# Attention context of two heads in one group of four products per key block, with four transposed-probability buffers

## The chip, the cores and the metric

The kernel runs on one core of one Trainium2 chip. The metric is the device time of one execution in microseconds. One profiled execution of the kernel before stands beside its timed runs.

## What is computed

One transformer layer for 16 samples of 512 positions and 256 features: a modulated layer norm, attention with 16 heads of 16 features and relative position terms, a residual, and a mixture of 32 experts with 8 active ones. Only attention is touched:

```python
Q, K, V = _heads(x @ Wq.T + bq), _heads(x @ Wk.T + bk), _heads(x @ Wv.T + bv)
scores = jnp.einsum('bhqd,bhkd->bhqk', Q, K) * scale
c2p = take_along_axis(einsum('bhqd,shd->bhqs', Q, pos_key) * scale, rel_pos, -1)
p2c = take_along_axis(einsum('bhkd,shd->bhks', K, pos_query) * scale, p2c_pos, -1)
scores = scores + c2p + swapaxes(p2c, -1, -2)
probs = jax.nn.softmax(scores, axis=-1)
ctx = jnp.einsum('bhqk,bhkd->bhqd', probs, V)
```

## The kernel before

`build_attention` (line 590) runs after the projections and ahead of the experts. It walks 16 samples (the loop `turns`), in each 16 heads, and in each head four tiles of 128 queries: 64 tiles a sample, 1024 in all. Every engine has a program of its own, in a fixed order, and they meet at counting semaphores.

**TensorE**, step k (line 942). `score` of tile t = k + LEAD: one or two products of queries with keys (L911, L913), then two or three transposes that add the sheared position table PS (L917). `turn` of tile tr = k + TLEAD: four transposes of the exponentials (L926). In two of four steps `generate` (L897) makes half of the position tables of the head four ahead. Last the context (L961): key block k % 4 of the head whose tile k belongs to, as two fp32 products (w = 0, 1) of 256 queries each, beside one another in two groups of 32 columns of the array. An even head takes column groups 0 and 32, an odd head 64 and 96. Each product is two instructions in the trace.

**VectorE**: `bias` (L858) adds the sheared table CS, scales and takes the maximum; `c_copy` (L847) fetches generated tables out of PSUM; every eighth step one copy takes a pair of heads' context to `cx` (L885).

**ScalarE**: `exp` (L814), `p_copy` (L807), and `copy` (L822), which takes the transposed exponentials to `probsT`. There are two such buffers, one for each head of a pair; `copy` waits until the head two before has been summed.

**GpSimd**: `fix` (L787, L792) corrects the generated tables of each head, C first, then P.

**SyncE** issues every transfer of this stage, on one queue. After four heads' writes and three heads' shears ahead of the loop, head n of the loop is this (line 737):

```python
sp.wait_ge(scored, at(it * TILES + TT * (n + 1)))
load_head(it, n + LOAD)
shear(it, n + SHEAR)      # waits for the write of that head
write(it, n + AHEAD)      # waits for GpSimd's fix
```

SHEAR is 3 and AHEAD is 4. So `shear` of head n + 3 (six reads out of the scratch tensors scrC and scrP, L715 and L721) waits for the landing of `write` of the same head (two writes of 512 KB, L701), which was issued at the end of the pass before. At n = 3 and n = 11 a store of context (L727) and a load of values (L690) come in after `write`. TensorE's `score` waits for the shear of PS at each head's first tile, VectorE's `bias` for the shear of CS.

LEAD is 6 and TLEAD is 4, so `score` runs two tiles ahead of `turn`, and `turn` four ahead of the context.

Of the kernel before, what the change touches and what calls it, by code (L numbers as in the profile page):

```python
# [28 lines left out]
P = 128  # L29
# [560 lines left out]
def build_attention(nc, d):  # L590
# [7 lines left out]
    with ExitStack() as ctx:  # L598
# [5 lines left out]
        LOAD = 6  # L604
        AHEAD = 4
        SHEAR = 3
        LEAD, TLEAD = TT + 2, TT
        ident = sb("at_ident", [P, P])
        tri = sb("at_tri", [P, 2, P])
        tri_val = sb("at_tri_val", [P, 2, TT - 1, P])  # L610
# [7 lines left out]
        PS = [sb(f"at_PS{i}", [P, TT, T]) for i in range(NB)]  # L618
        scores = [sb(f"at_scores{i}", [P, T]) for i in range(2)]
        probs = [sb(f"at_probs{i}", [P, T]) for i in range(2)]  # L620
        probsT = [sb(f"at_probsT{i}", [P, TT, T]) for i in range(2)]
        negmax = sb("at_negmax", [P, TT])
        cx = [sb(f"at_cx{u}", [P, PAIRS // 2, 2 * P]) for u in range(2)]
        b_C, b_P = ps("at_bC"), ps("at_bP")
# [40 lines left out]
                yield k, t, k + TLEAD, g // TT + AHEAD, g % TT if g % TT < 2 else None  # L665


        before = {TT - 1: (0, AHEAD, 0), TT: (0, AHEAD, 1)}

        @block.sync  # L670
        def _(sp):
# [129 lines left out]
        @block.scalar  # L801
        def _(act):
            def p_copy(it, n, half):
                act.wait_ge(p_made, at(it * 2 * H + 2 * n + half + 1))
                if half == 0:
                    act.wait_ge(written[1][n % NB], dma_at(use(it, n, NB)))
                nc.scalar.activation(genP[n % NB][:, 2 * half:2 * half + 2, :],  # L807
                                     b_P[:, :].rearrange("p (a s) -> p a s", a=2), ACT.Copy).then_inc(p_out, 1)

            def exp(it, t):  # L810
                n, qb = t // TT, t % TT
                act.wait_ge(biased, at(it * TILES + t + 1))
                act.wait_ge(turned, at(it * TILES + t - 1))
                nc.scalar.activation(probs[t % 2][:, :], scores[t % 2][:, :], ACT.Exp,  # L814
                                     bias=negmax[:, qb:qb + 1], scale=-1.0).then_inc(exped, 1)

            def copy(it, tr):
                n, qb = tr // TT, tr % TT
                act.wait_ge(turned, at(it * TILES + tr + 1))
                if qb == 0:  # L820
                    act.wait_ge(summed, at(it * TILES + TT * (n - 1)))
                nc.scalar.activation(probsT[n % 2][:, :, qb * P:(qb + 1) * P], b_T[tr % 2][:, :]  # L822
                                     .rearrange("p (k q) -> p k q", q=P), ACT.Copy).then_inc(copied, 1)

            for n in range(AHEAD):
                for half in range(2):
                    p_copy(0, n, half)
            for t in range(LEAD):
                exp(0, t)
                if t in before:  # L830
                    p_copy(*before[t])
                if t >= 2:
                    copy(0, t - 2)
            with turns(act) as it:
                for k, t, tr, g, half in steps():
                    exp(it, t)
                    if half is not None:
                        p_copy(it, g, half)
                    copy(it, tr)

        @block.vector
        def _(dve):
            def c_copy(it, n, half):
                dve.wait_ge(c_made, at(it * 2 * H + 2 * n + half + 1))
                if half == 0:
                    dve.wait_ge(written[0][n % NB], dma_at(use(it, n, NB)))
                nc.vector.tensor_copy(genC[n % NB][:, 2 * half:2 * half + 2, :],  # L847
                                      b_C[:, :].rearrange("p (a s) -> p a s", a=2)).then_inc(c_out, 1)

            def bias(it, t):  # L850
                n, qb = t // TT, t % TT
                dve.wait_ge(scored, at(it * TILES + t + 1))
                dve.wait_ge(exped, at(it * TILES + t - 1))
                if qb == 0:
                    dve.wait_ge(sheared[0][n % NB], dma_at(PIECES * (use(it, n, NB) + 1)))
                dve.sem_inc(settled, 1)

                nc.vector.tensor_tensor_reduce(  # L858
                    out=scores[t % 2][:, :], in0=b_S[t % 2][:, :], in1=CS[n % NB][:, qb, :],
                    scale=-SCALE, scalar=BIG, op0=ALU.add, op1=ALU.min,  # L860
                    accum_out=negmax[:, qb:qb + 1]).then_inc(biased, 1)

            for u in range(2):
                nc.vector.memset(b_X[u][:, :], 0.0).then_inc(x_cleared, 1)
            dve.wait_ge(zeroed, 1)
            for n in range(AHEAD):
                for half in range(2):
                    c_copy(0, n, half)
            for t in range(LEAD):
                bias(0, t)  # L870
                if t in before:
                    c_copy(*before[t])
            with turns(dve) as it:
                for k, t, tr, g, half in steps():
                    bias(it, t)
                    if half is not None:
                        c_copy(it, g, half)
                    if k % (2 * TT) == 2 * TT - 1:

                        pair = k // (2 * TT)  # L880
                        u, g = pair // (PAIRS // 2), pair % (PAIRS // 2)
                        dve.wait_ge(summed, at(it * TILES + k + 1))
                        if g == 0:
                            dve.wait_ge(ctx_out[u], dma_at(STORES * (it + u)))
                        nc.vector.tensor_copy(cx[u][:, g, :], b_X[pair % 2][:, 0:2 * P]).then_inc(paired, 1)  # L885

        @block.tensor
        def _(pe):
# [52 lines left out]
            with turns(pe) as it:  # L941
                for k, t, tr, g, half in steps():
                    score(it, t)
                    turn(it, tr)
                    if half is not None:
                        generate(it, g, half)
                    n, kb = k // TT, k % TT
                    if kb == 0:
                        pe.wait_ge(copied, at(it * TILES + k + TT))
                    pair = n // 2  # L950
                    u, g = pair // (PAIRS // 2), pair % (PAIRS // 2)
                    if k % (2 * TT) == 0:
                        pe.wait_ge(paired, at(it * PAIRS + pair - 1))
                        if g == 0:
                            pe.wait_ge(val_in[u], dma_at(it + 1))

                    h = n % 2
                    rows = DKS if h else 32
                    for w in range(2):
                        r = 64 * h + 32 * w  # L960
                        mm = nc.tensor.matmul(b_X[pair % 2][r:r + rows, 0:2 * P],  # L961
                                              val[u][:, g, kb, DKS * h:DKS * h + rows],
                                              probsT[h][:, kb, w * 2 * P:(w + 1) * 2 * P],
                                              start=kb == 0, stop=kb == TT - 1)
                    mm.then_inc(summed, 1)


def build_post(nc, d):

# [1267 lines left out]
```

## Time and profile before

| | before |
|---|---|
| median of 3 runs | 4916.29 us (4904.07 to 4924.08) |
| profiled execution | 4899.27 us, its span 4897.1 us |
| span busy: PE, DVE, ACT, POOL | 79%, 56%, 49%, 47% |
| time of DMA packets on the one hardware queue | 73.0% of 16 engines' span |
| attention's loop, about | 440 to 2793 us of the span |

The page gives busy time by engine, and the span in 40 slices of 122 us. Nineteen slices, 4 to 22, hold the attention. A slice's digit is its busy share in tenths; the row PEclk is TensorE's granted clock in tenths of 2.4 GHz. Times in the rows below count from the start of the span. SPq is SyncE issuing a transfer. In a timeline, the columns are start, duration, engine, line, operation, output and inputs, shape and count; a bracket gives idle time ahead of it and what ended it.

### The profile page before, as it was taken

The numbers are of one execution on the slowest core, as the hardware profiler recorded it, in microseconds if no ns is written. First come the engines' busy times: TensorE is split into PE (matmuls) and PEld (weight loads), VectorE is DVE, ScalarE is ACT, GpSimd is POOL, SyncE is SP. The second block draws the span as 40 slices with busy tenths as digits, with TensorE's granted clock in tenths as the row PEclk, the third lists the DMA queues.
The fourth block names the chain that finished last, engine by engine and source line by source line (L and its number), as shares of the span: only waits on it lengthen the run. The fifth ranks groups of instructions, "written<-read, shape, count | busy, mean of one in ns | idle before, by whom it ended". The sixth has DMA issues, their size and how long they took to land. (4 is left out here: it accounts for less than half of the span.)

```text
span 4897.1 us, 88649 instructions
## 1 busy us (share of the span) xinstructions
PE 3890.4 (79%) x23281; PEld 2769.1 (57%) x23281; DVE 2726.1 (56%) x6213; ACT 2413.3 (49%) x4369; POOL 2308.9 (47%) x2329
## 2 busy tenths in 40 slices
PE   6685999999999999999999753344359999998343
PEld 4563666665665666566656453333248878777332
DVE  3662444444444444444444455555348888877787
ACT  0342666665666566666666500000047777777110
POOL 0004443343443344334434237777747777777343
PEclk7896999999999999999999855555579999999666
DMA  4698999999999999999999844555678888887777
GB/s 128 225 313 242 266 280 278 275 279 281 274 284 274 273 281 281 272 281 275 274 280 278 264 137 180 187 186 186 259 275 282 277 274 276 272 276 262 291 291 290
DMA packets 830726, 1268.40 MB, mean 259 GB/s; under 512 B 78168, under 2 KB 660217, under 8 KB 821340
## 3 DMA queue, kind: packets, MB, share of 16 engines
q1 hardware_dynamic: 775212, 1099.89, 73.0%
q0 software_dynamic: 55296, 167.85, 8.7%
q10 hardware_dynamic: 176, 0.20, 0.0%
q8 instruction: 15, 0.25, 0.0%
q14 instruction: 27, 0.22, 0.0%
HBM read 689.50 MB, written 578.14 MB: 259 GB/s over the span
## 5 line engine op out<-in xcount | busy, mean ns | idle before, releaser
L858 DVE CUSTOM_DVE_ANT_0 at_scores<-at_bS,at_CS 128x512 f32<-128x512 f32 x1030 | 712.4, 692 | 1219.6 <-PE at_bS L917 1217.2
L814 ACT ACTIVATE at_probs<-at_scores,at_negmax 128x512 f32<-128x512 f32 x1030 | 744.2, 722 | 876.4 <-DVE at_negmax L858 872.3
L787 POOL TENSOR_TENSOR at_tri_val<-at_tri,at_genC 128x384 f32<-128x384 f32 x260 | 216.5, 833 | 1392.6 <-DVE at_genC L847 1392.4
L1654 POOL DMA_INDIRECT yk<-sx_y,sx_ids x640 | 666.6, 1042 | 300.4 <-issue 222.9
L961 PE MATMUL at_bX<-at_probsT,at_val 128*32 128x256 f32 (+1 forms) x4096 | 650.0, 396 | 4.6 <-ACT at_probsT L822 3.4
L926 PE MATMUL at_bT<-at_ident,at_probs 128*128 128x128 f32 x4112 | 633.3, 278 | 0.0
L822 ACT ACTIVATE at_probsT<-at_bT 128x512 f32<-128x512 f32 x1028 | 598.8, 582 | 0.0
L1201 POOL DMA_INDIRECT rows<-po_hrow,po_idx x512 | 510.9, 998 | 154.4 <-issue 152.6
L917 PE MATMUL at_bS<-at_ident,at_PS 128*128 128x128 f32 x2575 | 520.5, 301 | 0.0
L926 PEld LDWEIGHTS at_bT<-at_ident,at_probs 128*128 128x128 f32 x4112 | 495.4, 144 | 0.4 <-issue 0.4
L913 PE MATMUL at_bS<-at_st 48*128 48x512 f32 (+3 forms) x1030 | 364.2, 354 | 47.8 <-DMA at_PS<-scrP 47.3
L847 DVE COPY at_genC<-at_bC 128x512 f32<-128x512 f32 x522 | 360.4, 690 | 37.2 <-POOL at_cx L775 18.2
L917 PEld LDWEIGHTS at_bS<-at_ident,at_PS 128*128 128x128 f32 x2575 | 269.5, 143 | 186.0 <-issue 119.4
L911 PEld LDWEIGHTS at_bS<-at_st 64*128 64x128 f32 x772 | 145.1, 188 | 335.4 <-issue 215.6
L807 ACT ACTIVATE at_genP<-at_bP 128x512 f32<-128x512 f32 x522 | 301.7, 578 | 53.0 <-PE at_bP L897 52.9
L1821 PE MATMUL sx_px<-sx_ident,sx_xr 128*128 128x128 f32 x1296 | 186.6, 283 | 147.7 <-DMA sx_xr<-rows 123.1
L897 PE MATMUL at_bC<-at_tab,at_st 64*128 64x256 f32 x1044 | 267.6, 337 | 45.0 <-DMA at_st<-stack 40.7
L911 PE MATMUL at_bS<-at_st 64*128 64x128 f32 (+2 forms) x772 | 302.8, 392 | 0.0
L1529 PE MATMUL po_ph<-po_ident,po_hn 128*128 128x128 f32 x128 | 31.5, 427 | 329.2 <-DVE po_hn L1364 329.2
L913 PEld LDWEIGHTS at_bS<-at_st 48*128 48x128 f32 x1030 | 197.7, 192 | 159.3 <-issue 143.1
L792 POOL TENSOR_TENSOR at_genP<-at_genP,at_tri_val 128x384 f32<-128x384 f32 x260 | 260.1, 1000 | 20.4
L792 POOL TENSOR_TENSOR at_genC<-at_genC,at_tri_val 128x384 f32<-128x384 f32 x260 | 259.6, 998 | 20.4
(282 smaller groups left out, 7448.9 us busy)
## 6 DMA issues: line engine op xcount, KB each, us to landing
scrC<-at_genC SPq DMA_DIRECT2D x260, 512.0 KB, 4.9
scrP<-at_genP SPq DMA_DIRECT2D x260, 512.0 KB, 5.7
sx_xr<-rows SPq DMA_DIRECT2D x164, 640.0 KB
at_CS<-scrC SPq DMA_DIRECT2D x518, 160.0 KB, 3.1
at_PS<-scrP SPq DMA_DIRECT2D x518, 160.0 KB, 3.8
fi_yk<-yk SPq DMA_DIRECT2D x18, 4096.0 KB, 13.1
at_CS<-scrC SPq DMA_DIRECT2D x259, 256.0 KB, 3.5
at_PS<-scrP SPq DMA_DIRECT2D x259, 256.0 KB, 4.3
```

The lines of the kernel that those rows point to most:

```text
L792: nc.gpsimd.tensor_tensor(gen[:, r, cols], gen[:, r, cols], tri_val[:, k, :, :], ALU.add).then_inc(fixed, 1)
L814: nc.scalar.activation(probs[t % 2][:, :], scores[t % 2][:, :], ACT.Exp, bias=negmax[:, qb:qb + 1], scale=-1.0).then_inc(exped, 1)
L822: nc.scalar.activation(probsT[n % 2][:, :, qb * P:(qb + 1) * P], b_T[tr % 2][:, :] .rearrange("p (k q) -> p k q", q=P), ACT.Copy).then_inc ...
L847: nc.vector.tensor_copy(genC[n % NB][:, 2 * half:2 * half + 2, :], b_C[:, :].rearrange("p (a s) -> p a s", a=2)).then_inc(c_out, 1)
L858: nc.vector.tensor_tensor_reduce(out=scores[t % 2][:, :], in0=b_S[t % 2][:, :], in1=CS[n % NB][:, qb, :], scale=-SCALE, scalar=BIG, op0=AL ...
L911: nc.tensor.matmul(b_S[t % 2][:, 0:qb * P], st[u][left, 0, q], st[u][left, 1, 0:qb * P], start=True, stop=True, skip_group_check=True)
L913: nc.tensor.matmul(b_S[t % 2][:, qb * P:T], st[u][right, 0, q], st[u][right, 1, qb * P:T], start=qb == 0, stop=True, skip_group_check=True)
L917: mm = nc.tensor.matmul(b_S[t % 2][:, kb * P:(kb + 1) * P], PS[n % NB][:, kb, q], ident[:, :], start=False, stop=True, is_transpose=True, ...
L926: mm = nc.tensor.transpose(b_T[tr % 2][:, kb * P:(kb + 1) * P], probs[tr % 2][:, kb * P:(kb + 1) * P], ident[:, :])
L961: mm = nc.tensor.matmul(b_X[pair % 2][r:r + rows, 0:2 * P], val[u][:, g, kb, DKS * h:DKS * h + rows], probsT[h][:, kb, w * 2 * P:(w + 1) * ...
L1201: nc.gpsimd.indirect_dma_start(d["rows"], bass.IndirectOffsetOnAxis(ap=idx[u][:, t, k:k + 1], axis=0), hrow[u][:, t, :], None).then_inc(sc ...
L1654: nc.gpsimd.indirect_dma_start(d["yk"], bass.IndirectOffsetOnAxis(ap=ids[j][:, t:t + 1], axis=0), y[j][:, t, :], None).then_inc(added[j % ...
```

## The change

The context of an even step k (k % 2 == 0) is now that of both heads of a pair for key block k % 8 / 2: four products behind one another, into column groups 0, 32, 64 and 96. Odd steps have none. The second head's exponentials must exist at the pair's first context, so LEAD goes from 6 to 10 and TLEAD from 4 to 8: `score` stays two tiles ahead of `turn`, and `turn` is eight ahead of the context. `probsT` gets four buffers (16 KB more on each partition); `copy` waits for the pair before. `summed` counts key blocks of a pair. The prologue scores ten tiles in place of six, with four half-generations in place of two.

```diff
-        LEAD, TLEAD = TT + 2, TT
+        LEAD, TLEAD = 2 * TT + 2, 2 * TT
-        probsT = [sb(f"at_probsT{i}", [P, TT, T]) for i in range(2)]
+        probsT = [sb(f"at_probsT{i}", [P, TT, T]) for i in range(4)]
-        before = {TT - 1: (0, AHEAD, 0), TT: (0, AHEAD, 1)}
+        before = {n * TT + TT - 1 + half: (0, n + AHEAD, half) for n in range(2) for half in range(2)}
                 if qb == 0:
-                    act.wait_ge(summed, at(it * TILES + TT * (n - 1)))
-                nc.scalar.activation(probsT[n % 2][:, :, qb * P:(qb + 1) * P], b_T[tr % 2][:, :]
+                    act.wait_ge(summed, at((it * PAIRS + n // 2 - 1) * TT))
+                nc.scalar.activation(probsT[n % 4][:, :, qb * P:(qb + 1) * P], b_T[tr % 2][:, :]
-                        dve.wait_ge(summed, at(it * TILES + k + 1))
+                        dve.wait_ge(summed, at((it * PAIRS + pair + 1) * TT))
-                    n, kb = k // TT, k % TT
-                    if kb == 0:
-                        pe.wait_ge(copied, at(it * TILES + k + TT))
-                    pair = n // 2
-                    u, g = pair // (PAIRS // 2), pair % (PAIRS // 2)
-                    if k % (2 * TT) == 0:
-                        pe.wait_ge(paired, at(it * PAIRS + pair - 1))
-                        if g == 0:
-                            pe.wait_ge(val_in[u], dma_at(it + 1))
-
-                    h = n % 2
-                    rows = DKS if h else 32
-                    for w in range(2):
-                        r = 64 * h + 32 * w
-                        mm = nc.tensor.matmul(b_X[pair % 2][r:r + rows, 0:2 * P],
-                                              val[u][:, g, kb, DKS * h:DKS * h + rows],
-                                              probsT[h][:, kb, w * 2 * P:(w + 1) * 2 * P],
-                                              start=kb == 0, stop=kb == TT - 1)
-                    mm.then_inc(summed, 1)
+                    if k % 2 == 0:
+                        pair, kb = k // (2 * TT), k % (2 * TT) // 2
+                        u, g = pair // (PAIRS // 2), pair % (PAIRS // 2)
+                        if kb == 0:
+                            pe.wait_ge(copied, at(it * TILES + k + 2 * TT))
+                            pe.wait_ge(paired, at(it * PAIRS + pair - 1))
+                            if g == 0:
+                                pe.wait_ge(val_in[u], dma_at(it + 1))
+                        for h in range(2):
+                            rows = DKS if h else 32
+                            for w in range(2):
+                                r = 64 * h + 32 * w
+                                mm = nc.tensor.matmul(b_X[pair % 2][r:r + rows, 0:2 * P],
+                                                      val[u][:, g, kb, DKS * h:DKS * h + rows],
+                                                      probsT[2 * (pair % 2) + h][:, kb, w * 2 * P:(w + 1) * 2 * P],
+                                                      start=kb == 0, stop=kb == TT - 1)
+                        mm.then_inc(summed, 1)
```

## Rows read from the trace of the kernel before

**Rows 1.** The page, part 1: busy time by engine over the span.
```profile
PE 3890.4 (79%) x23281; PEld 2769.1 (57%) x23281; DVE 2726.1 (56%) x6213; ACT 2413.3 (49%) x4369; POOL 2308.9 (47%) x2329
```

**Rows 2.** One 500 us stretch of the attention: busy us by engine, clock, DMA share, GB/s.
```profile
1000.00:1500.00 500.00, 493.64 (x3124) 304.89 (x3123) 237.47 (x575) 317.65 (x549) 198.16 (x219) 0.97 0.95 279
```

**Rows 3.** Timeline of TensorE, one head at the full clock.
```profile
1999.12 0.49 PE L913 MATMUL at_bS<-at_st 48*128 48x512 f32 x1
...
2002.94 0.61 PE L961 MATMUL at_bX<-at_probsT,at_val 128*17 128x256 f32 x4
2003.48 0.39 PE L911 MATMUL at_bS<-at_st 64*128 64x256 f32 x1
...
2007.89 0.49 PE L913 MATMUL at_bS<-at_st 48*128 48x512 f32 x1
```

**Rows 4.** Timeline of SyncE's issues; an L715 of at_CS opens each head's shears.
```profile
467.00 1.23 SPq L715 DMA_DIRECT2D at_CS<-scrC  x2
...
574.58 1.24 SPq L715 DMA_DIRECT2D at_CS<-scrC  x2
...
2003.71 0.36 SPq L701 DMA_DIRECT2D scrC<-at_genC  x1
...
2009.02 1.23 SPq L715 DMA_DIRECT2D at_CS<-scrC  x2
...
2698.96 1.23 SPq L715 DMA_DIRECT2D at_CS<-scrC  x2
...
2761.21 1.24 SPq L715 DMA_DIRECT2D at_CS<-scrC  x2
...
2771.44 1.23 SPq L715 DMA_DIRECT2D at_CS<-scrC  x2
```

**Rows 5.** DMA issues by line, 574 to 2771.5 us: count, KB, median us to landing.
```profile
scrC<-at_genC SPq DMA_DIRECT2D x240, 512.0 KB, 4.9
...
at_PS<-scrP SPq DMA_DIRECT2D x240, 256.0 KB, 4.3
```

**Rows 6.** SyncE's waits, 500 to 2700 us: us in total, times, longest.
```profile
SPq L709 <- DMA scrC<-at_genC: 331.6, 145, 3.5
...
SPq L701 <- POOL at_genP L792: 20.1, 21, 1.4
SPq L701 <- POOL at_genC L792: 16.9, 23, 1.5
SPq L684 <- PE at_bS L917: 14.7, 18, 3.5
```

**Rows 7.** TensorE's waits for other work, 500 to 2700 us, same columns.
```profile
PE at_bS L913 <- DMA at_PS<-scrP: 31.8, 33, 2.7
...
PEld at_bX L961 <- ACT at_probsT L822: 19.6, 117, 0.2
```

**Rows 8.** Timeline of TensorE around times of the lower clock.
```profile
437.86 0.79 PE L913 MATMUL at_bS<-at_st 48*128 48x512 f32 x1 [15.52 <-DMA at_PS<-scrP]
...
455.25 1.07 PE L961 MATMUL at_bX<-at_probsT,at_val 128*32 128x256 f32 x4
...
646.48 0.49 PE L913 MATMUL at_bS<-at_st 48*128 48x512 f32 x1 [1.45 <-DMA at_PS<-scrP]
...
648.66 1.04 PE L961 MATMUL at_bX<-at_probsT,at_val 128*17 128x256 f32 x4
...
1160.76 0.47 PE L911 MATMUL at_bS<-at_st 64*128 64x128 f32 x1
...
1176.33 0.47 PE L911 MATMUL at_bS<-at_st 64*128 64x128 f32 x1
```

**Rows 9.** SyncE's timeline at the end of the attention; L1102 opens the next stage.
```profile
2792.56 0.60 SPq L721 DMA_DIRECT2D at_PS<-scrP  x1
...
2794.45 1.27 SPq L727 DMA_DIRECT2D ctxd<-at_cx  x1
2803.19 1.28 SPq L1102 DMA_DIRECT2D po_ctx<-ctxd  x2
```

## The prediction

> **What bounds the kernel now.** I read the page first: TensorE is the busiest engine [rows 1]. That would make it the bound, and a change that shortens its work a clear gain. The split by stage shows a second candidate: in the attention TensorE is busy 493.6 of 500 us, but the 16 DMA engines are busy 0.95 of the time as well [rows 2]. So the question is which of the two waits for the other, and busy shares can't answer it.
>
> The timeline of TensorE gives its own pace. Where nothing holds it, one head takes 2007.89 - 1999.12 = 8.77 us [rows 3]. The timeline of SyncE gives the pace of the transfers. From the shear at 574.58 to the one at 2771.44 there are 240 heads [rows 4, 5], so 2196.86 / 240 = 9.15 us a head. The transfers are the slower by 0.38 us. Within a group of eight heads, seven passes take (2761.21 - 2698.96) / 7 = 8.89 us and the pass with the context store and the value load 10.23 us [rows 4].
>
> Who waits, then? SyncE waits at least 331.6 us of 2200 for its own writes to land, but 14.7 us for TensorE and 37.0 us for GpSimd's tables, which come from TensorE's products [rows 6]. One pass is a closed loop: the shear's six issues, then the write (issued 2003.71), whose landing takes 4.9 us in the median [rows 5], and only then the next head's shear (2009.02) [rows 4]. No engine but SyncE and the DMA engines is in it. TensorE in turn waits 33 times, up to 2.7 us, for the sheared table [rows 7]. It is almost always busy only because its own pace is within 4% of the loop's. The loop of write, landing and shear is the bound, and TensorE lies just under it.
>
> **The change part by part.**
>
> *Context.* One step's products, from their start to the next score, take 2003.48 - 2002.94 = 0.54 us [rows 3]. Two products of a step lie in two column groups in that time. If four do so too, a head has two such stretches in place of four: 2 x 0.54 = 1.08 us less, and TensorE's head goes from 8.77 to about 7.7 us, for 256 heads 276 us of its own time. None of it is on the path that sets the end while the loop takes 9.15 us: TensorE will wait about 1.45 us at each head's first tile for the shear instead. What is late next is what is late now, the landing of the write.
>
> *What a faster TensorE still gives.* It can only take away SyncE's waits for TensorE and GpSimd: at most 14.7 + 37.0 = 52 us, at least nothing [rows 6]. Seven undisturbed passes take 8.89 us, against (8 x 9.15 - 10.23) / 7 = 9.00 on average; 0.11 x 7/8 x 240 = 23 us lies between them [rows 4]. Part of that spread is the landing itself, so I take half: **-12 us**.
>
> *Start.* From 467.00 to 574.58 eleven passes take 9.78 us each, since TensorE started late at the lower clock and SyncE caught up with it [rows 4, 8]. At 9.15 that would be 6.9 us less. Against it, the prologue runs ten tiles without context, and the fast clock may come later. I take **-5 us**, between -7 and +5.
>
> *End.* The scores run four tiles further ahead, so the last context needs the head whose shear is issued last, at 2792.56, while before it needed the one before [rows 9]. It lands about 4.3 us later [rows 5], at 2796.9. Then come a step with generation and context (a quarter of 8.77 us [rows 3] and somewhat more, so 2.4), a last score and the copy of the pair, by estimate 2.3 us: the context store goes out near 2801.6 in place of 2794.45. Before, it took 8.74 us to the next stage, behind two writes [rows 9]; now those have landed, so I count about 6. **+5 us**, between 0 and +9.
>
> *Waits that move.* The pair's first context waits for the copy of the tile just turned one step before, as it did; now this comes once in eight steps. It costs 19.6 us today at 0.2 us each [rows 7], and the step ahead of it loses 0.54 us of cover; 128 pairs x 0.6 us = 77 us of TensorE time, all inside the 1.45 us that each head has spare. Behind the wait are queued the next score and the next generation; VectorE has work from the score before. `copy`'s own wait is for a pair summed more than a step earlier, and SyncE's waits for `paired` come with the scores at least 7 tiles past them: nothing. The larger `probsT` moves no data.
>
> *Clock.* TensorE will idle at every head. In this trace a wait of 1.45 us at 646.48 was followed by the lower clock: four context instructions at 648.66 took 1.04 us, as at 1.2 GHz in 455.25 (1.07), where 2002.94 shows 0.61 [rows 3, 8]. A head then takes 1176.33 - 1160.76 = 15.57 us [rows 8]; less two context stretches of about 1.0 us it will be 13.6, which is 4.4 us over the loop. Some of that is covered. SyncE's shear may be issued as soon as the head three before is scored, two heads of 9.15 us ahead of its use, and takes 0.9 for the load, 3.9 to issue and 4.3 to land: 18.3 - 9.1 = about 9 us of cover, or two heads at the lower clock. Short stretches cost nothing; I put **+4 us** for longer ones, between 0 and the price of the rival below.
>
> The sum against the profiled execution (4897.1 us of span and 2.2 around it): 4899.3 - 12 - 5 + 5 + 4 = 4891.3, 8 us less. That execution lies 17.0 us under the median of the runs shown, so on the median: 4916.3 - 8 = **4908 us**.
>
> **The rivals.**
>
> *The loop follows TensorE.* If the 9.15 us are a common pace that TensorE sets, the whole 276 us come: about 4640 us. For it: TensorE's share is 98.7% [rows 2]. Against it: at least 332 us of waits for landings to 52 us for others [rows 6]. A tenth, with part of the gain counted in.
>
> *The clock stays low (slower).* Its place is TensorE's queue in the attention, its price 4.4 us for each head at 1.2 GHz beyond the 9 us of cover, and it decides from stretches of about 28 us on. For it: from 437.86 to 455.25 TensorE worked at 1.2 GHz with scores, transposes and generation, and the faster clock came only behind the first context products; in 1160 to 1176 a whole head went by at the lower clock though TensorE never stopped [rows 8]. The change halves the time in context products and adds a wait to each head. Against it: a TensorE that is behind doesn't wait, and the lapses of this trace ended by themselves, with the clock 0.97 over 500 us [rows 2]. With 30 heads beyond cover 132 us: about 5045 us; with all of them it would be past 6000.
>
> *Four don't run side by side (slower).* If each of the eight passes had to wait for the one before, at about 0.21 us of streaming (0.54 us hold two passes and a start), a stretch would take some 1.8 us; two of them 3.6 in place of 2.2 us, TensorE's head 10.2 us, 1.0 over the loop: 256 us, some 5170. The 0.54 us for two groups speak against it [rows 3]. The Trainium skill, "TensorE: Matmul & The Clock Gate", Part 3, says that a load of weights overlaps running products only when the row groups differ; here all four use all 128 rows, so by that rule this rival would hold. The row shows two groups with the same rows sharing 0.54 us, so the trace doesn't bear the rule out for column groups. If four groups run as two pairs, TensorE keeps 8.77 us, and the time is that of the kernel before.
>
> **How the numbers follow.** The forecast has 0.66, the loop that follows 0.10, the low clock 0.20, products one behind another 0.04. Around the forecast alone I expect 4870 to 4945. The range reaches down to 4865 and up to 5070, so that it takes in the low clock at 30 heads; the fast rival and the last one stay outside, with a part of the low clock's tail. About 0.5%, 25 us, is what a measurement of this kernel can tell from no change. Of the forecast 0.12 lies past -0.5% and 0.06 past +0.5%. Faster: 0.12 + 0.10 = 0.22. Slower: 0.06 + 0.20 + 0.04 = 0.30, of which I take 0.03 back for low clocks that stay under 25 us: 0.27. Same: 0.51.
>
> **What would show it.** In the profile after: context groups of eight instructions in about 0.6 us, half as many; TensorE's busy share in the attention down to about 0.87; waits of `score` for the sheared PS at nearly each head, 250 to 350 us in total; SyncE's passes still 9.1 us; its waits for TensorE near zero; more and shorter stretches at 1.2 GHz. I am wrong if SyncE's passes fall under 8.9 us (the loop followed), if context groups last over 1 us (no fourfold overlap), or if SyncE's wait for `scored` grows past 50 us (TensorE at the lower clock became the bound).

## The result: slower by 1.1%, and the profile after

The kernel after takes 4964.2 us in the median of four runs, the kernel before 4912.0 us in four runs beside it: a ratio of 1.0107, with a 95% interval of 1.0074 to 1.0139. The forecast was 4908 us and most likely no difference that can be told. The time lies inside the range given, but the change is slower by more than 0.5%, which the forecast held for less likely than no change.

The page of the profiled execution after answers to [rows 1]; with 4976.4 us it lies 12 us over the median of its kernel, while that of before lies 13 under the median here:

```profile
span 4974.6 us, 88897 instructions
PE 3798.4 (76%) x23322; PEld 2833.7 (57%) x23322; DVE 2722.4 (55%) x6223; ACT 2412.2 (48%) x4379; POOL 2313.3 (47%) x2329
...
PEclk7896888888888888888888855565579999999666
...
q8 instruction: 151, 2.47, 0.2%
...
L913 PE MATMUL at_bS<-at_st 48*128 48x512 f32 (+3 forms) x1034 | 389.3, 376 | 161.7 <-DMA at_PS<-scrP 160.8
L959 PE MATMUL at_bX<-at_probsT,at_val 128*32 128x256 f32 (+1 forms) x4096 | 369.3, 439 | 53.6 <-ACT at_probsT L822 53.5
```

TensorE has less to do, by 92 us of busy time, and the context (L959) waits 53.5 us for the copy, where 77 were costed. One line looks like nothing and is the answer: the queue that fetches instructions carried 151 packets. In the page of the kernel before the same line reads:

```profile
q8 instruction: 15, 0.25, 0.0%
```

The stretch from 1000 to 1500 us after answers to [rows 2] (columns: stretch, its length, busy time of TensorE, weight loads, VectorE, ScalarE and GpSimd, granted clock, DMA share, GB/s):

```profile
1000.00:1500.00 500.00, 454.69 (x3026) 305.22 (x3026) 228.35 (x557) 306.46 (x532) 192.88 (x214) 0.87 0.92 271
```

TensorE is no longer full, but the DMA engines are less full too, 0.92 for 0.95 and 271 GB/s for 279. Whoever sets the pace in the attention got slower. The waits from 500 to 2700 us, SyncE's first and then TensorE's, answer to [rows 6, 7] (line, what is waited for: us in total, times, longest):

```profile
SPq L709 <- DMA scrC<-at_genC: 339.2, 140, 4.8
SPq L715 <- DMA scrC<-at_genC: 224.6, 73, 4.9
SPq L715 <- DVE at_negmax L858: 34.1, 71, 0.6
SPq L701 <- POOL at_genC L792: 9.8, 32, 0.4
SPq L701 <- POOL at_genP L792: 5.2, 12, 1.1
...
PE at_bS L913 <- DMA at_PS<-scrP: 136.2, 96, 3.6
PE at_bX L959 <- ACT at_probsT L822: 47.8, 90, 0.7
```

SyncE's wait for TensorE is gone and that for GpSimd fell from 37.0 to 15.0 us. TensorE's own waits grew, that for the shear from 31.8 to 136.2 us, as a faster TensorE behind the same loop must. But none of the waits of SyncE, which sets the pace, grew by more than 12 us. Yet, taken from the starts of the content table's shears, 230 passes last 9.412 us each, against 9.158 before. What grew is in no list of waits. It is in the timeline of SyncE's issues, which answers to [rows 4] (start, duration, line, transfer, number of issues joined):

```profile
2004.85 1.23 SPq L715 DMA_DIRECT2D at_CS<-scrC  x2
2006.12 0.60 SPq L721 DMA_DIRECT2D at_CS<-scrC  x1
...
2014.04 2.09 SPq L715 DMA_DIRECT2D at_CS<-scrC  x2
2016.18 0.59 SPq L721 DMA_DIRECT2D at_CS<-scrC  x1
```

The same two issues take 1.23 us in one pass and 2.09 us in the next. In the 3 us from 2014.0 the DMA view (queue: packets, MB, share) has a packet of instructions:

```profile
q8 instruction: 1, 0.02, 2.6%
```

From 600 to 2600 us I counted in the trace the single shear issues over 0.75 us: 90, against 4 before; what they take beyond the usual 0.59 us adds up to 61.8 us. 86 of the 90 start within 2 us of one of 120 packets of instructions, each of which lasts 1.10 us in the mean; before, that stretch has no such packet. The passes themselves show it: of 172 passes away from the context store and the value load, the 66 with a long shear issue last 9.53 us in the mean and the 106 without one 9.00; before, such passes last 8.91. Over the 258 passes 0.254 us each make 66 us. (The two profiled spans are 77.5 us apart: 62.7 up to the last shear, 4.0 in the end of the attention, and 10.8 in the later stages. Those stages vary by as much among the runs below, whether their passes are long or not: from their first issue to the end they take 2093.5 to 2111.1 us. The medians are 52 us apart.)

Where do the packets come from? TensorE's attention loop runs its body once for each sample, that is for 16 heads, and in both kernels the body holds 2006 recorded instructions, so it isn't the body that grew. 120 packets in 2000 us are 9 in each run through the loop's body of 16 x 9.41 = 150.6 us: eight steps of some 240 recorded instructions, and a short one of some 60 where the loop returns to its start. The prologue ahead of the loop has 242 recorded instructions of TensorE for 148 before (the longer lead adds four scores, four turns and two half-generations). That is what moved the loop in its code. The theory: lying over nine blocks of 256, it is fetched again each time through, and most of the fetches hold up one of SyncE's DMA issues.

### The profile page after: what moved, and what is told of

Read it like the earlier page. It is cut to its first block and busy times, and to the rows that moved or that the text cites. A ratio compares the mean times of both kernels' runs of the same rounds, so it can differ in the third digit from the quotient of the medians.

```text
span 4974.6 us, 88897 instructions
## 1 busy us (share of the span) xinstructions
PE 3798.4 (76%) x23322; PEld 2833.7 (57%) x23322; DVE 2722.4 (55%) x6223; ACT 2412.2 (48%) x4379; POOL 2313.3 (47%) x2329
## 5 line engine op out<-in xcount | busy, mean ns | idle before, releaser
L926 PE MATMUL at_bT<-at_ident,at_probs 128*128 128x128 f32 x4128 | 699.5, 298 | 0.0
L917 PE MATMUL at_bS<-at_ident,at_PS 128*128 128x128 f32 x2585 | 567.1, 323 | 0.0
L926 PEld LDWEIGHTS at_bT<-at_ident,at_probs 128*128 128x128 f32 x4128 | 552.9, 156 | 0.7 <-issue 0.4
L913 PE MATMUL at_bS<-at_st 48*128 48x512 f32 (+3 forms) x1034 | 389.3, 376 | 161.7 <-DMA at_PS<-scrP 160.8
L959 PE MATMUL at_bX<-at_probsT,at_val 128*32 128x256 f32 (+1 forms) x4096 | 369.3, 439 | 53.6 <-ACT at_probsT L822 53.5
L917 PEld LDWEIGHTS at_bS<-at_ident,at_PS 128*128 128x128 f32 x2585 | 293.0, 154 | 189.4 <-issue 115.8
L911 PEld LDWEIGHTS at_bS<-at_st 64*128 64x128 f32 x775 | 158.4, 204 | 317.8 <-issue 229.9
L911 PE MATMUL at_bS<-at_st 64*128 64x128 f32 (+2 forms) x775 | 325.1, 420 | 6.9 <-DVE at_negmax L858 3.5
L913 PEld LDWEIGHTS at_bS<-at_st 48*128 48x128 f32 x1034 | 217.1, 210 | 186.7 <-issue 144.4
L897 PE MATMUL at_bC<-at_tab,at_st 64*128 64x256 f32 x1048 | 278.4, 348 | 48.0 <-DMA at_st<-stack 44.1
```

Source lines behind the costliest of these rows:

```text
L911: nc.tensor.matmul(b_S[t % 2][:, 0:qb * P], st[u][left, 0, q], st[u][left, 1, 0:qb * P], start=True, stop=True, skip_group_check=True)
L913: nc.tensor.matmul(b_S[t % 2][:, qb * P:T], st[u][right, 0, q], st[u][right, 1, qb * P:T], start=qb == 0, stop=True, skip_group_check=True)
L917: mm = nc.tensor.matmul(b_S[t % 2][:, kb * P:(kb + 1) * P], PS[n % NB][:, kb, q], ident[:, :], start=False, stop=True, is_transpose=True, ...
L926: mm = nc.tensor.transpose(b_T[tr % 2][:, kb * P:(kb + 1) * P], probs[tr % 2][:, kb * P:(kb + 1) * P], ident[:, :])
L959: mm = nc.tensor.matmul(b_X[pair % 2][r:r + rows, 0:2 * P], val[u][:, g, kb, DKS * h:DKS * h + rows], probsT[2 * (pair % 2) + h][:, kb, w ...
```

## The experiments

Each row is the median of several runs with the kernel before run on the same chip; a ratio is to that. Passes are means over the same 230 heads of each trace. The three light kernels leave out part of the transfers, so their output isn't the reference's.

| kernel | us | ratio, 95% interval | pass, us | packets of instructions |
|---|---|---|---|---|
| after | 4964.2 | 1.0107, 1.0074 to 1.0139 | 9.41 | 151 |
| after, loop at slot 0 | 4908.8 | 0.9987, 0.9965 to 1.0010 | 9.15 | 16 |
| after, slot 20 | 4908.8 | 0.9997, 0.9983 to 1.0011 | 9.15 | 16 |
| after, slot 60 | 4971.5 | 1.0111, 1.0075 to 1.0148 | 9.38 | 151 |
| before, slot 100 | 4974.5 | 1.0120, 1.0064 to 1.0177 | 9.39 | 150 |
| before, write first, slot 0 | 4811.1 | 0.9785, 0.9733 to 0.9838 | 8.78 | 16 |
| after, write first, slot 0 | 4772.6 | 0.9696, 0.9646 to 0.9746 | 8.62 | 16 |
| before, tables in turn, slot 0 | 4809.0 | 0.9782, 0.9758 to 0.9806 | 8.78 | 16 |
| after, tables in turn, slot 0 | 4643.1 | 0.9439, 0.9415 to 0.9463 | 8.06 | 16 |
| after, tables in turn, slot 100 | 4691.5 | 0.9550, 0.9521 to 0.9578 | 8.29 | 151 |
| before, light, slot 0 | 4804.7 | 0.9787, 0.9756 to 0.9819 | 8.78 | 16 |
| after, light, slot 0 | 4536.4 | 0.9226, 0.9204 to 0.9248 | 7.68 | 16 |
| after, light, slot 100 | 4538.9 | 0.9253, 0.9226 to 0.9281 | 7.70 | 151 |

### The loop at another place in its code

A loop can be told at which slot of a block of 256 instructions its first one stands; what lies between is filled up. Nothing else of the kernel changes.

```diff
-        def turns(eng):
-            return nc.Fori(0, TURNS, engines=[eng.engine], hint_back_edge=True)
+        def turns(eng, head_slot=None):
+            return nc.Fori(0, TURNS, engines=[eng.engine], hint_back_edge=True, head_slot=head_slot)
...
-            with turns(pe) as it:
+            with turns(pe, {pe.engine: 0}) as it:
```

> The changed kernel, with the first instruction of TensorE's attention loop placed at the start of a block of 256 instructions; the same work in the same order. Fetch theory: the changed kernel's TensorE loop (2006 recorded instructions a pass) now lies across nine blocks of 16 KB where it lay across eight before, because the prologue grew by 94 instructions; it is fetched anew in every pass (151 packets of 16 KB on queue q8 against 15), and each fetch holds up SyncE's transfers by about 0.7 us in every second head. Then q8 falls back to about 15 packets, SyncE's passes from 9.41 to 9.15 us, and the time to about 4900 us, 0.985 to 0.99 of the changed kernel and within 0.5% of before. Clock theory: the slowdown comes from TensorE's waits at each head and the lower clock behind them (0.87 against 0.97 in the attention); then nothing changes: about 4964 us, clock 0.87, passes 9.4 us.

Measured: 4908.8 us, no difference to the kernel before that can be told, and 55 us under the kernel after as it was. The edit's logic costs nothing; the loss is the place of the loop. In the same stretch as above (window view):

```profile
1000.00:1500.00 500.00, 460.08 (x3107) 308.01 (x3105) 234.91 (x573) 315.59 (x548) 196.23 (x217) 0.89 0.94 279
```

The 279 GB/s of [rows 2] are back, with TensorE at 0.92 of the time. The long issues fell to 6 from 600 to 2600 us, with no packet of instructions among them.

The other way round, the kernel before with its loop moved to slot 100:

```diff
-            with turns(pe) as it:
+            with turns(pe, {pe.engine: 100}) as it:
```

> The kernel before, with the first instruction of TensorE's attention loop at instruction 100 of a block of 256; nothing else is changed. Fetch theory: the loop of 2006 instructions then lies across nine blocks, q8 shows about 150 packets, SyncE's passes take 9.3 to 9.45 us in place of 9.15, and the kernel is 50 to 75 us slower than before (4962 to 4987 us), though TensorE's products are the old ones and its clock stays 0.96 to 0.98 or little less. Clock theory: no difference, 4912 us.

Measured: 4974.5 us, 1.2% slower, with nothing of the change in it. Its page has

```profile
q8 instruction: 150, 2.46, 0.2%
```

and from 600 to 2600 us 70 long issues, 63 of them within 2 us of a packet. So the effect doesn't need the change; it needs the place.

Is it the block's edge, or the number of blocks? Two more places for the kernel after, slots 20 and 60:

```diff
-            with turns(pe, {pe.engine: 0}) as it:
+            with turns(pe, {pe.engine: 20}) as it:
```

> The kernel after with the first instruction of TensorE's attention loop at slot 20 of a block of 256. The trace has 2006 TensorE instructions a pass, so 20 + 2006 = 2026 end within eight blocks (2048). If the number of blocks decides: instruction fetches only in the first pass (about 16 packets), 4909 us as at slot 0. If only a loop that starts on a block's edge is spared: about 150 packets and 4964 us.

> The kernel after with the loop's first instruction at slot 60: 60 + 2006 = 2066 reach 18 instructions into a ninth block. If the number of blocks decides: every pass is fetched again, about 150 packets, SyncE's passes 9.4 us and about 4964 us, though only a few instructions lie past the eighth block. If a few instructions too many cost only their own fetch (one packet a pass, about 30 in all): about 4915 us.

Measured: 4908.8 and 4971.5 us. Slot 20 isn't an edge and is spared; slot 60 reaches 18 recorded instructions into a ninth block and pays for all nine each time through. (The trace may not record every instruction; that slot 20 is spared and slot 60 pays puts the loop's real length between 1989 and 2028.) The number of blocks decides, and there is no half price: the page has

```profile
q8 instruction: 16, 0.26, 0.0%
```

for slot 20 and 151 for slot 60, and the trace of slot 60 has 84 long issues, 81 of them by a packet.

### The order of SyncE's loop

Now the claim that the loop of write, landing and shear bounds both kernels. If it does, putting other issues between a write and the shear that reads it must help. First, the write ahead of the shear, with TensorE's loop at slot 0:

```diff
-                    shear(it, n + SHEAR)
                     write(it, n + AHEAD)
+                    shear(it, n + SHEAR)
```

> The kernel before (loop head at the start of a block), with one edit in SyncE's loop: the write of head n + 4 is issued ahead of the shear of head n + 3, so that the write a shear waits for is a whole pass old. Loop theory (the pass is bound by write, landing, shear in a row, not by the DMA engines' rate): SyncE's waits for landings vanish, the pass falls to TensorE's own 8.77 us, and the time falls by 0.38 x 250 = 95 us to about 4817 us (4800 to 4840). Rate theory (16 engines busy 0.95 of the time are full): at most 10 us.

Measured: 4811.1 us, and TensorE busy 498.8 of 500 us. The loop was the bound, by 2.2%, and TensorE is the next one: 8.78 us a head, where the prediction read 8.77 from the timeline. (This trace has 246 shear issues over 0.75 us from 600 to 2600 us and not one packet of instructions there: a fetch isn't the only thing that makes an issue long, and the count speaks for fetches only beside a run in the same order, as above.)

> The changed kernel with the same edit of SyncE's loop and the loop head at the start of a block. Loop theory: with the landing out of the pass the next bound is TensorE at 7.4 to 7.95 us a head (mean 7.66) or the transfers' own rate: 2.41 MB a head at the 380 GB/s of undisturbed stretches is 6.4 us, with reads at 250 GB/s some 7.8 us. So 7.7 to 8.1 us a head, 250 x (9.15 - 7.9) = 310 us less than before: about 4600 us (4540 to 4680); the context in one group of four is then worth about 200 us against the run with the old products. Rate theory: as the changed kernel with its loop at a block's start, about 4900 us.

Measured: 4772.6 us. Faster than the run beside it, but 170 us short of what I expected. SyncE's waits from 500 to 2700 us in it:

```profile
SPq L701 <- POOL at_genP L792: 310.2, 250, 1.4
SPq L701 <- POOL at_genC L792: 258.1, 141, 4.8
```

and the timeline of one pass (GpSimd's four operations and SyncE's write that follows them; in brackets how long the engine stood idle and for whom):

```profile
2004.03 0.83 POOL L787 TENSOR_TENSOR at_tri_val<-at_tri,at_genC 128x384 f32<-128x384 f32 x1 [4.23 <-DVE at_genC L847]
...
2004.94 0.99 POOL L792 TENSOR_TENSOR at_genC<-at_genC,at_tri_val 128x384 f32<-128x384 f32 x1
2005.90 0.83 POOL L787 TENSOR_TENSOR at_tri_val<-at_tri,at_genP 128x384 f32<-128x384 f32 x1
2005.97 0.36 SPq L701 DMA_DIRECT2D scrC<-at_genC  x1
2006.81 1.01 POOL L792 TENSOR_TENSOR at_genP<-at_genP,at_tri_val 128x384 f32<-128x384 f32 x1
2007.84 0.36 SPq L701 DMA_DIRECT2D scrP<-at_genP  x1
2008.31 1.52 SPq L715 DMA_DIRECT2D at_CS<-scrC  x2
```

The write now needs GpSimd's fix of the table of the head just generated (3.79 us from 2004.03 to 2007.82), and the shears, though ready, stand behind it in SyncE's queue. My reading: a new closed round, from TensorE's generation over copy, fix, write and shear to the score two heads later. It stands between the two bounds that I had counted with, and I had looked at neither GpSimd's nor SyncE's queue for it.

If that is so, the shear of a table must not stand behind the fix of the other. The two tables in turn:

```diff
-                for k, (t, src) in enumerate((("scrC", genC), ("scrP", genP))):
+                for k in tables:
+                    t, src = (("scrC", genC), ("scrP", genP))[k]
...
-                    shear(it, n + SHEAR)
-                    write(it, n + AHEAD)
+                    for k in range(2):
+                        shear(it, n + SHEAR, (k,))
+                        write(it, n + AHEAD, (k,))
```

> The kernel before, its TensorE loop at slot 0 of a block of 256 instructions, with SyncE's two tables taken in turn: shear of the content table, write of the content table, shear of the position table, write of the position table. Each write's landing then has a shear and a write of the other table (about 3.6 us) in front of its reader. Theory (SyncE's round of shear, write and landing is what bounds the kernel before): a head falls to what TensorE needs, 8.77 us by the prediction, or to the 8.6 us of the round through GpSimd's fix that write-first showed after the change, whichever is longer, so about 4810 us and TensorE busy over 0.99 of a middle stretch. Rival (the transfers themselves are full, and any order gives the same): about 4910 us.

> The kernel after at slot 0 with the same order of SyncE as in the run beside it. If the fix of a table on GpSimd and its wait on SyncE close a round of about 8.6 us a head whatever the order, the time is that of write-first after the change, 4773 us, within 20. If the position table's write alone was late there, and the two rounds now run beside each other, SyncE has about 7.8 us of issues a head and TensorE 7.7, so 4600 to 4680 us, and the waits for GpSimd's two fixes fall below 250 us each in the 2.2 ms looked at.

Measured: 4809.0 and 4643.1 us. The kernel before stops at TensorE's 8.78 us a head, as in write-first. The kernel after goes on to 8.06 and is 5.6% faster than the kernel before, the best of all that compute the whole thing; 166 us of it come only with the change of the context. Its window and its largest waits of SyncE (lines stand one to three further down: L717 is the shear, L711 its wait for the write, L702 the write):

```profile
1000.00:1500.00 500.00, 476.06 (x3564) 324.27 (x3568) 268.54 (x657) 357.28 (x626) 228.29 (x252) 0.98 1.07 318
```

```profile
SPq L711 <- DMA scrC<-at_genC: 186.2, 142, 1.8
SPq L711 <- DMA scrP<-at_genP: 168.9, 213, 1.2
SPq L717 <- DMA scrC<-at_genC: 129.8, 78, 3.1
...
SPq L702 <- POOL at_genC L795: 14.6, 25, 1.3
```

GpSimd is all but out of it, with 22 us of waits for 568, and the landings are waited for again, at 318 GB/s for 279.

### TensorE alone

To see what the change is worth where nothing but TensorE bounds, both kernels ran with less to transfer: half of each table's write and the two edge pieces of each shear left out, so the output isn't the reference's.

```diff
-        PIECES = 3
+        PIECES = 2
...
-                    sp.dma_start(d[t][i, P:P + size].rearrange("(t p n) -> p t n", p=P, n=PITCH)[:, :, 0:S],
-                                 src[i][:, :, :]).then_inc(written[k][i], 16)
+                    sp.dma_start(d[t][i, P:P + size].rearrange("(t p n) -> p t n", p=P, n=PITCH)[:, 0:2, 0:S],
+                                 src[i][:, 0:2, :]).then_inc(written[k][i], 16)
...
-                    b = dst[i][:, :, :]
-                    sp.dma_start(bass.AP(b.tensor, b.offset, [list(b.ap[0]), [3 * T + 2 * P, 2], [1, EDGE]]),
...
```

> The kernel before at slot 0 with less to transfer, so that TensorE alone is left to bound it: only two of the four query tiles of each table are written, and the two edge pieces of each shear are left out (its output is therefore not the reference's). TensorE does all its work. Expected: a head takes 8.77 us, about 4815 us, TensorE busy over 0.99 of a middle stretch. If TensorE isn't near its bound, the time stays above 4860 us.

> The kernel after at slot 0 with the same cuts as in the run beside it (half of each table's write and the edge pieces of each shear left out, so its output is not the reference's). The prediction put the change at 1.08 us of TensorE a head, 256 heads, so 276 us under the run beside it: about 4540 us, if nothing but TensorE bounds both. If the clock falls once TensorE has idle time, the gain shrinks or turns round: stretches at 1.2 GHz, and a time above 4700 us. If the fixes on GpSimd close the next round, 8.3 to 8.6 us a head and 4700 to 4770 us, with SyncE waiting for GpSimd.

Measured: 4804.7 and 4536.4 us, 268 us apart where 276 were worked out, and passes of 8.78 and 7.68 us. The window view, of before light and then of after light:

```profile
1000.00:1500.00 500.00, 498.89 (x3248) 309.12 (x3248) 246.31 (x597) 330.57 (x570) 206.59 (x228) 1.00 0.60 170
```

```profile
1000.00:1500.00 500.00, 481.98 (x3710) 329.68 (x3710) 279.90 (x685) 370.18 (x651) 236.39 (x262) 1.00 0.69 194
```

The granted clock is 1.00 in both: TensorE's waits for ScalarE's copy, about 0.5 us once a pair, didn't bring it down.

### What a fetch holds up

Slot 100 costs about 60 us where SyncE's loop bounds. What does it cost in the two faster versions of the kernel after?

```diff
-            with turns(pe, {pe.engine: 0}) as it:
+            with turns(pe, {pe.engine: 100}) as it:
```

> The kernel after with SyncE's tables in turn, as in the version at 4643 us, but TensorE's loop at slot 100, so in nine blocks. SyncE issues about 7.8 us a head there against 8.1 a head in the mean, so nearly all of a delayed issue comes on the path: 4643 + about 60 = 4700 us. If the fetches only cost something where SyncE's wait for a landing follows the issue: under 15 us, about 4655.

> The light kernel after (half of each table's write and the edge pieces of each shear left out, so its output is not the reference's), where TensorE alone sets the pace and SyncE has slack, with the loop at slot 100, so in nine blocks. If the fetches cost only through SyncE's issues: 4536 us, within 12. If they hold up TensorE itself for 1.1 us each, nine a pass, sixteen passes: up to 150 us more, about 4690.

Measured: 4691.5 us, 48 more than at slot 0, and 4538.9 us, 2.5 more, which is within the runs' spread. So fetching its code again, 151 packets or not, costs TensorE next to nothing where TensorE is the bound.

It isn't quite free for it, though. Where the loop returns to its start, TensorE stands still at most returns of the runs with nine blocks. One return at slot 60, and what the list of waits from 500 to 2700 us makes of them ("issue" is a wait for nothing that the profile shows):

```profile
762.49 0.60 PE L926 MATMUL at_bT<-at_ident,at_probs 128*128 128x128 f32 x4
766.15 0.38 PE L911 MATMUL at_bS<-at_st 64*128 64x256 f32 x1 [3.06 <-issue]
```

```profile
PE at_bS L911 <- issue: 27.5, 11, 3.2
```

Over the 15 returns the gap between two products is 0.4 us in the mean in the kernel after, 2.1 at slot 60, 1.5 in the kernel before at slot 100, 1.6 with the tables in turn and 0.6 in the light kernel; in the runs with 16 packets no return has a gap. In the light kernel that makes 9 us in all, of which the time shows 2.5. In the kernel after it isn't the price: slot 60 has 31 us of such gaps for 7 at the place where the change had put the loop, and the same time. With the tables in turn it may be part of it. There 16 passes together grew by 3.7 us, 2.4 of them in the pass that holds the return and the two behind it, and SyncE's largest wait for GpSimd, whose tables come from TensorE, rose from 14.6 to 31.1 us (L702). How the 48 us divide between this and the long issues, the runs don't show.

## Why the prediction was wrong, point by point

**The step that failed** is the one that let SyncE's passes alone: the sum held them at 9.15 us less 12 us in all, and the last part said "SyncE's passes still 9.1 us". They took 9.41. What the change adds to the prologue was priced by its work alone, and its instructions, as code in front of a loop, at nothing. They pushed the loop into a ninth block: + 0.254 us a pass, + 66 us. None of the rivals had it. The slower rival that I gave the most weight, the low clock, ended on the right side for a reason that isn't the one at work. (Its price was also added up too high: 4908 - 4 + 132 is 5036, not 5045.)

The Trainium skill, "Runtime: NRT & Kernel Launch", section "Instruction fetch mechanics", gives TensorE room for 2048 instructions, refilled in blocks of 256, and calls the crossing of a block mostly hidden. Eight blocks are those 2048, and the runs agree: a loop in eight is fetched once and never again (16 packets), one in nine each time through (150). Hidden it nearly is for TensorE where it bounds (2.5 us), not for the kernel as a whole (48 to 66 us). The same section of the Trainium skill says that a taken branch to a place outside the current window of two pages forces a fetch before execution can go on. In nine blocks the trace agrees, with gaps of up to 3.2 us at the return; in eight blocks the return goes back over all of them and neither fetches nor waits, at slots 0 and 20 in all 15 returns, and the measurement decides.

**The rest of the sum** can be read from the kernel after at slot 0, profiled at a span of 4899.8 us, 2.7 more than the kernel before; the sum said 8 less.

- Fewer waits of SyncE, -12: measured -2 (230 passes of 9.149 for 9.158). The waits for TensorE and GpSimd did fall, from 52 to 8 us, but those for landings grew from 331.6 to 347.8 and from 228.6 to 246.7 us, and that for VectorE's `bias` from 22.7 to 45.7 us. I had counted on 12 us of them as gain; another wait stood behind nearly every one. SyncE's waits from 500 to 2700 us, a further row of before, and three of after at slot 0:

```profile
SPq L715 <- DMA scrC<-at_genC: 228.6, 69, 5.3
```

```profile
SPq L709 <- DMA scrC<-at_genC: 347.8, 149, 3.3
SPq L715 <- DMA scrC<-at_genC: 246.7, 76, 5.1
SPq L715 <- DVE at_negmax L858: 45.7, 89, 0.6
```

- Start, -5: measured 0. The shear of head 20 begins at 610.0 us for 610.2. The lower clock lasted longer, as the upper bound had it: from 405 to 575 us the granted clock was 0.77 for 0.85.
- End, +5: measured +3.7. From the last content shear to the next stage it takes 2806.38 - 2788.92 = 17.46 us for 2803.19 - 2789.38 = 13.81. The store went out at 2801.45, where 2801.6 was worked out:

```profile
2788.92 1.24 SPq L715 DMA_DIRECT2D at_CS<-scrC  x2
...
2801.45 0.36 SPq L727 DMA_DIRECT2D ctxd<-at_cx  x1
2806.38 1.28 SPq L1099 DMA_DIRECT2D po_ctx<-ctxd  x2
```

- Clock, +4: no loss to be seen. With the last shear 0.5 us earlier than before, the end and -0.5 in the later stages, the 2.7 us are accounted for.

**The bound** was read rightly: before, SyncE's loop at 9.15 us and TensorE at 8.77 behind it. Write-first took the loop away and the head fell to 8.78 us. That also puts an end to the rival that the loop follows TensorE: taking 1.1 us of TensorE's work off a head left the pass at 9.15.

**Context, 1.08 us a head:** measured 8.78 - 7.68 = 1.10 in the light pair. The timeline of TensorE after answers to [rows 3] (eight instructions, two for each of the four products, then the next score 0.55 us later, where it was four in 0.54):

```profile
1999.78 0.63 PE L959 MATMUL at_bX<-at_probsT,at_val 128*32 128x256 f32 x8 [0.52 <-ACT at_probsT L822]
2000.33 0.44 PE L911 MATMUL at_bS<-at_st 64*128 64x384 f32 x1
...
2003.67 0.49 PE L913 MATMUL at_bS<-at_st 48*128 48x512 f32 x1 [1.35 <-DMA at_PS<-scrP]
```

So four column groups do run side by side, and the last rival is out. The sentence of the Trainium skill that was named beside it, that a load of weights overlaps running products only when the row groups differ, isn't borne out here: four of the eight loads of this group, for all 128 rows, run in the trace from 1999.80 to 1999.91 us, while four products that began by 1999.80 run on past 2000.17. The wait for the copy once a pair (0.52 us here, 0.6 by the estimate) and the wait of the head's first tile (1.35 us, 1.45 by the estimate) are there too. The total of the latter was over-sized, 136.2 us for 250 to 350, and it came 96 times in some 234 heads, not at nearly each.

**The clock.** That total is small because TensorE fills the spare time at the lower clock. The lines after that wait show it: transposes of 0.60 us take 1.06 again from 2007.90 on, and the context 1.07, the duration that went with 1.2 GHz in [rows 8].

```profile
2004.36 0.60 PE L926 MATMUL at_bT<-at_ident,at_probs 128*128 128x128 f32 x4
...
2007.90 1.06 PE L926 MATMUL at_bT<-at_ident,at_probs 128*128 128x128 f32 x4
...
2011.31 1.07 PE L959 MATMUL at_bX<-at_probsT,at_val 128*32 128x256 f32 x8
```

Over 600 to 2600 us the clock is 0.97 before and 0.89 after at slot 0. "More and shorter stretches at 1.2 GHz" came, 51 in these 2000 us for 9, of 8.6 us in the mean for 13.7; the price of the rival didn't: SyncE's wait for TensorE doesn't appear in the list at all. At slot 0 TensorE is busy 0.92 x 9.15 = 8.4 us a head where 7.7 are its need at the full clock, and 8.4 is still under the loop. What I held for a risk took only time that nobody needed. It also spoiled two of the signs that the prediction named: TensorE's busy share was 0.91, not 0.87, and a context group over 1 us was to mean that the four don't run side by side, but 1.07 us is what a group takes at 1.2 GHz.

**What stays open:** why a packet of instructions holds up an issue of SyncE, in a queue that isn't the one fetching; the runs show that they fall together and that the one goes with the other, not by which path. And what closes the last 0.4 us in the best version (8.06 us for TensorE's 7.68): its waits name the landings, and its window a DMA share of 1.07, so the round or the plain rate of the transfers may be the bound there; no run in that order had less to transfer. The round through GpSimd's fix in write-first is read from the trace and from the fall of its waits once the tables were in turn; the fix itself was never shortened.

## What to carry to other kernels

Before a verdict on an edit ahead of or inside a long loop, compare the packets of the instruction queue in the two pages: here 15 and 151 told of a loss of 1.1% that was none of the edit's logic, and an unchanged kernel lost the same when its loop was moved. Where a queue's closed round of issue and landing is the bound, making the busiest engine faster gives nothing (0.9987), and turning the order of the issues gives 2.2% at once; only then does the faster engine pay, here another 3.4% (4809 to 4643 us). So look for the round first, then for the engine.

## What the runs showed of the hardware that I had not expected

- A TensorE loop of 2006 recorded instructions is fetched once when it lies in eight blocks of 256, and each time through when it reaches into a ninth, with 9 packets of 16 KB, about 1.1 us each. Reaching further costs no more: slots 60 (18 recorded instructions past the eighth block) and 100 (58) both make 150 or 151 packets and 1.1 to 1.2% (4971.5 us after, 4974.5 before).
- Where a loop in nine blocks returned to its start, TensorE stood still for 0.4 to 2.1 us in the mean of 15 returns, and up to 3.2 us; with eight blocks no return had a gap.
- Such a packet stretches a DMA issue of SyncE that meets it from 0.59 us to 1.3 in the mean (61.8 us over 90 issues). Where TensorE is the bound the kernel is no slower beyond its spread: 4536.4 us and 4538.9 us.
- From 1000 to 1500 us the granted clock was 1.00 in the light kernel after, where TensorE waited about 0.5 us once in two heads, and 0.89 in the kernel after at slot 0, where it also waited up to 3.5 us for a head's first tile, 0.5 us a head in the mean.
